# Rotary attention: the third value tile between the stacked keys and the stacked queries, and the end of the stage slot by slot

## The chip, the cores and the metric

The kernel runs as one program on the 8 cores of a Trainium2 chip. Each core computes two of the sixteen 128-token tiles of the answer, and no core talks to another. The metric is the time of the slowest core in microseconds (us) of device time. TensorE (PE in the rows) multiplies matrices; VectorE (DVE), ScalarE (ACT) and GpSimd (POOL) work element by element; SyncE (SP) issues the transfers.

## The reference

Two layers, each an attention and a mixture of experts, on x of 4 sequences x 512 tokens x 256 values in float32. The change lies in the attention of the second layer:

```python
xn = rms_norm(x, rms_w)
q, k, v = xn @ wq + bq, xn @ wk + bk, xn @ wv + bv      # 16 heads of 16 values
q, k = apply_rope(q), apply_rope(k)
scores = einsum('bshd,bthd->bhst', q, k) / sqrt(16), causal
probs = softmax(scores)
out = einsum('bhst,bthd->bshd', probs, v).reshape(B, S, 256)
x = out @ wo + bo + x
```

The mixture of experts behind it needs the whole of this x (layer norm, routing, then three products for each expert).

## The kernel before, in words

**Split numbers.** Every float32 operand of a product is held as a high part (rounded by ScalarE, `*_hi`) and a low part (the difference, `*_lo`), and `mm3` (L75 to L79) multiplies high by high, high by low and low by high: three matmuls.

**Tiles.** A core holds all 512 tokens of its sequence for the keys and values (four value tiles of 128 tokens), and two tiles of queries, called slots 0 and 1. The 16 heads are worked as four head tiles of four heads, t = 0 to 3; `LAST` is 3.

**Order of the work.** Each engine has its own list, written out by hand in the functions `gpsimd`, `scalar`, `vector` and `tensor` of `rotary_attention`, and runs it strictly in that order. Semaphores (`wait_ge`, `then_inc`) tie the lists together. Nothing else sets the order.

**The start of the heads.** TensorE projects keys and queries. VectorE turns them by the rotary tables, ScalarE rounds them, VectorE forms the low parts (L1272, L1301). `keys_stacked(0)` and `queries_stacked(0)` (L1455, L1456) multiply them by a selecting matrix, so that four heads lie in separate rows. `values(2)` (L1426, L1427 for the bias, then six matmuls of L77 to L79) is the third value tile; `values(3)` the fourth. ScalarE and VectorE then write `a_q_stack` from PSUM (L1166, L1309), one masked copy per head, and only then can `scores(0, 0)` (L1481) begin.

**A head tile.** Scores for the row maxima (L1481, VectorE takes the maxima, L1319), scores again with keys in the rows (`keys`, L1505 and L1508), ScalarE's exponential into `a_prob` (L1178), and the weighted sum of the values (L1519). The sums over keys come out in a row of the same product; ScalarE copies it to `a_o_raw` (L1185).

**The end.** For head tile 3 the sums are spread by TensorE (`sums_last`, L1544), VectorE takes the reciprocal (L1352) and multiplies (`a_o_t`, L1355), ScalarE rounds to `a_o_hi` (L1190), and VectorE forms `a_o_lo` (L1360), once for each slot: this is part `LAST` (slot 0) and part `LAST + 1` (slot 1). `projected(k, i)` multiplies head tile k of slot i by wo (`mm3`), four head tiles into one bank for each slot. VectorE's `added(slot)` (L1394) adds the bank to the residual in `xo`. The low parts of head tiles 0 to 2 are formed by GpSimd (`low`, L1113).

**Other work in the same lists.** The weights of the next mixture of experts lie in a ring of chunks of 128x768. ScalarE rounds a chunk in one instruction of L164, and GpSimd forms its low part in six pieces of 128x128 (L170). These stand between the steps of the attention. `keep_clock` (L86) are matmuls whose result nobody reads.

Of the kernel before, what the change touches and what calls it, by code (L numbers as in the profile page):

```python
# [14 lines left out]
f32 = mybir.dt.float32  # L15
# [3 lines left out]
ALU = mybir.AluOpType  # L19
# [944 lines left out]
def top_route(sb, s, n):  # L964
# [15 lines left out]
    def vector(dve, step, logits, side, meanwhile):  # L980
# [51 lines left out]
TILE_STEP = tuple(slice(a, b + 1, b - a) for a, b in OWN)  # L1032
A1_SEMS = ("x_in stats moments var_eps ln_var rstd0 chain xr xhat xsum xT_psum xT_hi xT_lo "
           "k_psum q_psum v_psum v_sb k_prod q_prod k_rot q_rot k_hi q_hi rot_lo ks_psum ks qs_psum qs_act qs_dve "
           "score_psum max parts mT_psum mT mT_dve key_psum prob ot_psum o_raw picked residual sum_psum recip inv_psum o_t o_hi o_lo o_lo_last wo_psum x_out")


def first_query(j):
# [4 lines left out]
def rotary_attention(nc, ctx, kept, x, xo, psum, con, conb, s, weights, stream):  # L1043
# [52 lines left out]
    def gpsimd(pool):  # L1096
        pool.wait_ge(s["xhat"], 1)
        pool.tensor_tensor(xhat[:, :, :], xhat[:, :, :], x[:, :, :], ALU.add).then_inc(s["xsum"], 1)

        def residual():  # L1100
            pool.wait_ge(s["xsum"], 1)
            for q in range(NS):
                pool.tensor_scalar(pa[:, q, :], xhat[:, per_slot * q, :], pick(per_slot * q), None, ALU.mult).then_inc(s["picked"], 1)
            for q in range(NS):
                pool.tensor_scalar(pb[:, q, :], xhat[:, per_slot * q + 1, :], pick(per_slot * q + 1), None, ALU.mult).then_inc(s["picked"], 1)
            pool.wait_ge(s["picked"], 2 * NS)
            pool.tensor_tensor(pa[:, :, :], pa[:, :, :], pb[:, :, :], ALU.add).then_inc(s["picked"], 1)
            pool.wait_ge(s["picked"], 2 * NS + 1)
            pool.tensor_tensor(xo[:, :, :], pa[:, :, :], rows[:, D:2 * D].unsqueeze(1).broadcast_to([P, NS, D]), ALU.add).then_inc(s["residual"], 1)

        def low(t):
            pool.wait_ge(s["o_hi"], t + 1)
            pool.tensor_tensor(o_lo[:, t, :], o_t[t % 2][:, :], o_hi[:, t, :].bitcast(f32), ALU.subtract).then_inc(s["o_lo"], 1)  # L1113

        pool.wait_ge(s["parts"], TOPS)
        residual()
        for t in (1, 2):
            pool.wait_ge(s["parts"], TOPS * (t + 1))
            for c in range(CH0 + NEXT + 2 * t - 2, CH0 + NEXT + 2 * t):
                stream.low(pool, c, 6)  # L1120
        low(0)
        pool.wait_ge(s["parts"], NST * TOPS)
        stream.low(pool, CH0 + NEXT + 4, 6)
        low(1)
        low(2)
        stream.low(pool, CH0 + NEXT + 5, 6)

    def scalar(act):
        act.preload_act_table_set(LN_EXP_SET)
        act.wait_ge(ready["small"], 48)  # L1130
        for f in range(2):
            act.wait_ge(s["var_eps"], f + 1)
            act.activation(lnv[:, :, tiles_of(f)], ve[:, :, tiles_of(f)], ACT.Ln).then_inc(s["ln_var"], 1)
            act.wait_ge(s["ln_var"], f + 1)
            act.activation(r0[:, :, tiles_of(f)], lnv[:, :, tiles_of(f)], ACT.Exp, scale=-0.5).then_inc(s["rstd0"], 1)
            act.wait_ge(s["xT_psum"], f + 1)
            for k in range(KC):
                act.activation(xT_hi[:, k, of(f)], turned(f, k), ACT.Copy, scale=cols[:, 4 + k:5 + k]).then_inc(s["xT_hi"], 1)

        def keys_high(f):  # L1140
            act.wait_ge(s["k_rot"], f + 1)
            act.activation(krot_hi[:, of(f)], krot[:, of(f)], ACT.Copy).then_inc(s["k_hi"], 1)

        def values(m):
            act.wait_ge(s["v_psum"], m + 1)
            act.activation(vs[:, 2 * m:2 * m + 2, :, 0:DH1], v_bank(m).rearrange("p (i h v) -> p i h v", i=2, h=H1), ACT.Copy).then_inc(s["v_sb"], 1)

        keys_high(0)
        act.wait_ge(ready["pad"], 1)
        stream.high(act, CH0 + NEXT)  # L1150
        values(0)
        for c in range(CH0 + NEXT + 1, CH0 + RING - 3):
            stream.high(act, c)
        keys_high(1)
        stream.high(act, CH0 + RING - 3)
        act.wait_ge(s["q_rot"], 1)
        act.activation(qrot_hi[:, :], qrot[:, :], ACT.Copy).then_inc(s["q_hi"], 1)

        def k_stacked(t):
            act.wait_ge(s["ks_psum"], t + 1)  # L1160
            act.activation(k_stack[t % 3][:, :], stacks, ACT.Identity, bias=rope[:, R_ONES:R_ONES + 1]).then_inc(s["ks"], 1)

        def q_stacked(t):
            act.wait_ge(s["qs_psum"], t + 1)
            for hh in range(on_act(t)):
                last = act.activation(q_stack[t % 3][:, hh, :], (bank(3) if t == 0 else q_bank(t))[:, 0:TQ], ACT.Copy, scale=head(hh))  # L1166
            last.then_inc(s["qs_act"], 1)

        def maxima_turned(t):
            act.wait_ge(s["mT_psum"], t + 1)  # L1170
            for hh in range(HPT // 2):
                act.activation(max_rows(t, hh), max_turned(hh), ACT.Copy).then_inc(s["mT"], 1)

        def exps(t, u):
            act.wait_ge(s["key_psum"], NU * t + u + 1)
            if t >= 1:
                act.wait_ge(s["ot_psum"], NT * (t - 1) + KEYS[u][0] + 1)
            act.activation(prob[u][:, :], bank(4 + (NU * t + u) % KEY_BANKS), ACT.Exp, scale=0.5).then_inc(s["prob"], 1)  # L1178

        def finished_raw(part):  # L1180
            t, at = PARTS[part]
            act.wait_ge(s["ot_psum"], NT * t + NT * at.stop // TQ)
            if t >= 2:
                act.wait_ge(s["o_t"], t - 1)
            act.activation(o_raw[t % 2][:, at], outs(t, at), ACT.Copy).then_inc(s["o_raw"], 1)  # L1185

        def finished_hi(part):
            t, at = PARTS[part]
            act.wait_ge(s["o_t"], part + 1)
            act.activation(o_hi[:, t, at], o_t[t % 2][:, at], ACT.Copy).then_inc(s["o_hi"], 1)  # L1190

        k_stacked(0)
        q_stacked(0)
        k_stacked(1)
        q_stacked(1)
        values(1)
        maxima_turned(0)
        for t in range(NST):
            exps(t, 0)
            if t >= 1:  # L1200
                finished_raw(t - 1)
            exps(t, 1)
            exps(t, 2)
            if t + 2 < NST:
                k_stacked(t + 2)
            exps(t, 3)
            if t + 2 < NST:
                q_stacked(t + 2)
            else:
                stream.high(act, CH0 + RING + t - 4)  # L1210
            exps(t, 4)
            if t >= 2:
                finished_hi(t - 2)
            if t + 1 < NST:
                maxima_turned(t + 1)
            else:
                finished_raw(LAST)
            exps(t, 5)
        finished_hi(LAST - 1)
        finished_raw(LAST + 1)  # L1220
        finished_hi(LAST)
        finished_hi(LAST + 1)

    def vector(dve, add_experts):
# [118 lines left out]
        def scaled(t):  # L1343
# [2 lines left out]
                dve.wait_ge(s["o_lo"], t - 1)  # L1346
            dve.tensor_tensor(o_t[t % 2][:, :], o_raw[t % 2][:, :], spread_inv, ALU.mult).then_inc(s["o_t"], 1)

        def scaled_last(part):
            t, at = PARTS[part]  # L1350
            dve.wait_ge(s["sum_psum"], part + 1)
            dve.reciprocal(rinv[:, at], sums_at(part)).then_inc(s["recip"], 1)  # L1352
            dve.wait_ge(s["recip"], part + 1)
            dve.wait_ge(s["o_lo"], t - 1)
            dve.tensor_tensor(o_t[t % 2][:, at], o_raw[t % 2][:, at], rinv[:, at], ALU.mult).then_inc(s["o_t"], 1)  # L1355
# [11 lines left out]
        for t in range(NST):  # L1367
# [14 lines left out]
            else:  # L1382
                scaled(t - 1)
        dve.wait_ge(s["residual"], 1)
        scaled_last(LAST)
        low_last(LAST)
        scaled_last(LAST + 1)
        added(dve, 0)
        low_last(LAST + 1)
# [6 lines left out]
    def tensor(pe):  # L1396
# [149 lines left out]
        pe.wait_ge(ready["sel"], 1)  # L1546
        pe.wait_ge(s["rot_lo"], 2)
        keys_stacked(0)
        pe.wait_ge(s["rot_lo"], 3)
        queries_stacked(0)  # L1550
        values(2)
        for m in range(NU):
            scores(0, m)
            if m == 1:
# [48 lines left out]
        def projected(k, i):  # L1603

            tt = slice(i * P, (i + 1) * P)
            pe.wait_ge(*((s["o_lo"], k + 1) if k < LAST else (s["o_lo_last"], i + 1)))
            return mm3(pe, bank(2 + i)[:, 0:D], o_hi[:, k, tt], o_lo[:, k, tt], wo.hi[:, k, :], wo.lo[:, k, :], k == 0, k == LAST)

        sums_last(LAST)
        weighted(LAST, NT - 1)  # L1610
        pe.wait_ge(ready["wo"], 1)
        pe.wait_ge(s["max"], NU * NST)
        for k in range(LAST):
            for i in range(NS):
                projected(k, i)
            if k == 0:
                sums_last(LAST + 1)
        for i in range(NS):
            projected(LAST, i).then_inc(s["wo_psum"], 1)

    return {"gpsimd": gpsimd, "scalar": scalar, "vector": vector, "tensor": tensor, "added": added}
# [309 lines left out]
```

## Time and profile before

| | |
|---|---|
| median of 3 runs | 249.1 us (246.43 to 251.19) |
| profiled execution | 246.54 us |
| its span on the slowest core (core 7) | 244.3 us |
| spans of the eight cores | 241.7 to 244.3 us |
| busy share: PE, DVE, ACT, POOL | 92%, 65%, 52%, 50% |
| last chain of waits, share by engine | PE 75%, DVE 13%, ACT 3% |

A row of the timeline is one instruction, or several that follow one another: when it starts on its core, counted from the start of that core's span, how long it lasts, and in brackets how long its engine had been idle and which instruction it waited for. The granted clock is given as a share of TensorE's full 2.4 GHz. The chain of waits runs back from the last instruction; what lies beside it costs nothing.

### The profile page before, as it was taken

Reading aid. Unit: us, or ns where it says so; the run is one execution under the profiler, and the core shown is the slowest. Engines: PE = TensorE matmul, PEld = TensorE weight load, DVE = VectorE, ACT = ScalarE, POOL = GpSimd, SP = SyncE. Lnnn points to the kernel's source line nnn. Section 1 sums busy time; section 2 is a strip of 40 time slices with the busy share of each in tenths; the row PEclk is TensorE's granted clock in tenths of the full one; section 3 lists DMA queues with packets and bytes.
Section 4 is the critical chain, followed back from the end, with each engine's and each line's share of the span. In section 5 each row is a group of like instructions: output and inputs, shape, how many; then the busy total and the mean of one; then the engine's idle time right before and its main releaser. Section 6 shows DMA issues by size and latency. Waiting matters only on the chain.

```text
span 244.3 us, 4563 instructions; the slowest of 8 cores (241.7 to 244.3 us)
## 1 busy us (share of the span) xinstructions
PE 224.9 (92%) x1624; PEld 182.9 (75%) x1624; DVE 158.7 (65%) x432; ACT 127.2 (52%) x254; POOL 122.0 (50%) x145
## 2 busy tenths in 40 slices
PE   7688998799999999999897989998978999999994
PEld 3477866387788888889696745564647999999984
DVE  2879677859675656536876477874385977455572
ACT  2569874243445536344264157757625629666241
POOL 7238780200999436449002158565342569998100
PEclk9999999999999999999999599999999999999999
DMA  5999200492013333240830000000009804671001
GB/s 119 244 304 305 69 3 0 142 313 75 0 64 100 97 97 96 69 129 0 242 147 0 0 0 4 0 4 1 3 2 262 306 12 107 171 198 47 0 3 43
DMA packets 10166, 23.07 MB, mean 94 GB/s; under 512 B 2080, under 2 KB 3616, under 8 KB 10016
## 3 DMA queue, kind: packets, MB, share of 16 engines
q1 hardware_dynamic: 10144, 22.79, 31.5%
q8 instruction: 13, 0.21, 0.4%
q14 instruction: 9, 0.07, 0.1%
HBM read 22.52 MB, written 0.26 MB: 93 GB/s over the span
## 4 chain that ended last, share of the span: by engine, by line
PE 75%; DVE 13%; DMA 3%; ACT 3%; issue 2%; SPq 1%; POOL 0%; DVEq 0%; ACTq 0%
PE psum L77 20%; PE psum L78 18%; PE psum L79 18%; DMA a_cols<-in_cols 3%; PE psum L1481 3%; PE psum L1519 2%; PE psum L1505 2%; DVE psum L1319 2%; PE psum L533 2%; PE psum L1508 1%; DVE x_st L705 1%; DVE a_rinv L1352 1%; PE psum L843 1%; PE psum L86 1%; PE psum L549 1%
## 5 line engine op out<-in xcount | busy, mean ns | idle before, releaser
L170 POOL TENSOR_TENSOR ring_lo<-ring_raw,ring_hi 128x128 fp32r<-128x128 f32 (+2 forms) x101 | 84.8, 872 | 56.3 <-ACT ring_hi L164 24.1
L77 PE MATMUL psum<-x_xT_hi,ring_hi 128*128 128x256 f32 (+1 forms) x166 | 54.4, 328 | 0.0
L78 PE MATMUL psum<-x_xT_lo,ring_hi 128*128 128x256 f32 (+1 forms) x166 | 53.5, 322 | 0.0
L79 PE MATMUL psum<-x_xT_hi,ring_lo 128*128 128x256 f32 (+1 forms) x166 | 53.5, 322 | 0.0
L751 DVE TENSOR_TENSOR x_gat<-psum,x_sil 128x256 f32<-128x256 f32 (+1 forms) x41 | 21.5, 527 | 30.2 <-PE psum L79 29.5
L671 ACT ACTIVATE x_sil<-psum 128x256 f32<-128x256 f32 (+1 forms) x41 | 19.0, 468 | 33.9 <-PE psum L79 32.6
L164 ACT ACTIVATE ring_hi<-ring_raw 128x768 fp32r<-128x768 f32 x41 | 33.7, 844 | 3.0 <-DMA ring_raw<-in_f 3.0
L77 PEld LDWEIGHTS psum<-x_xT_hi,ring_hi 128*128 128x128 f32 x166 | 31.2, 188 | 2.8 <-issue 0.2
L79 PEld LDWEIGHTS psum<-x_xT_hi,ring_lo 128*128 128x128 f32 x166 | 31.2, 188 | 2.8
L77 PE MATMUL psum<-ring_hi,x_h_hi 128*128 128x256 f32 x114 | 32.6, 286 | 0.3 <-DVE x_h_lo L775 0.2
L78 PEld LDWEIGHTS psum<-x_xT_lo,ring_hi 128*128 128x128 f32 x166 | 31.2, 188 | 2.2
L78 PE MATMUL psum<-ring_lo,x_h_hi 128*128 128x256 f32 x114 | 31.9, 280 | 0.0
L79 PE MATMUL psum<-ring_hi,x_h_lo 128*128 128x256 f32 x114 | 31.8, 279 | 0.0
L692 ACT ACTIVATE x_h_hi<-psum 128x256 fp32r<-128x256 f32 (+1 forms) x38 | 18.0, 474 | 13.8 <-DVE psum L785 13.8
L785 DVE TENSOR_TENSOR psum<-psum,x_gat 128x256 f32<-128x256 f32 (+1 forms) x38 | 20.5, 540 | 5.3 <-PE psum L883 3.3
L77 PEld LDWEIGHTS psum<-ring_hi,x_h_hi 128*128 128x128 f32 x114 | 21.4, 188 | 1.6 <-DVE x_h_lo L775 0.7
L78 PEld LDWEIGHTS psum<-ring_lo,x_h_hi 128*128 128x128 f32 x114 | 21.4, 188 | 0.5
L775 DVE TENSOR_TENSOR x_h_lo<-psum,x_h_hi 128x256 fp32r<-128x256 f32 (+1 forms) x38 | 20.1, 529 | 2.4 <-ACT x_h_hi L692 2.0
L79 PEld LDWEIGHTS psum<-ring_hi,x_h_lo 128*128 128x128 f32 x114 | 21.5, 188 | 0.0
L1319 DVE CUSTOM_DVE_ANT_0 psum<-psum,conb 128x512 f32<-128x512 f32 (+1 forms) x32 | 17.3, 579 | 6.4 <-PE psum L1481 6.3
L1178 ACT ACTIVATE a_prob<-psum 128x512 f32<-128x512 f32 x24 | 14.2, 598 | 8.0 <-PE psum L1508 7.9
L1481 PE MATMUL psum<-a_k_stack,a_q_stack 128*128 128x512 f32 (+1 forms) x32 | 10.8, 415 | 1.1 <-ACT a_q_stack L1166 0.7
(313 smaller groups left out, 410.6 us busy)
## 6 DMA issues: line engine op xcount, KB each, us to landing
ring_raw<-in_f SPq DMA_DIRECT2D x41, 384.0 KB, 5.7
l_w_raw<-in_w SPq DMA_DIRECT2D x1, 1024.0 KB, 6.9
l_rope<-in_rope SPq DMA_DIRECT2D x1, 836.5 KB, 10.7
con<-in_con SPq DMA_DIRECT2D x1, 528.5 KB, 9.9
x<-in_x SPq DMA_DIRECT2D x2, 256.0 KB, 3.5
a_w_raw<-in_w SPq DMA_DIRECT2D x1, 512.0 KB, 7.7
l_sel_raw<-in_stack SPq DMA_DIRECT2D x1, 512.0 KB, 8.7
l_wo_raw<-in_wo SPq DMA_DIRECT2D x1, 512.0 KB, 9.7
```

Source lines behind the costliest of these rows:

```text
L77: pe.matmul(out, w_hi, x_hi, start=first, stop=False, skip_group_check=True)
L78: pe.matmul(out, w_hi, x_lo, start=False, stop=False, skip_group_check=True)
L79: return pe.matmul(out, w_lo, x_hi, start=False, stop=last, skip_group_check=True)
L164: act.activation(self.of(c).hi[:, :], self.of(c).raw[:, :], ACT.Copy).then_inc(self.s["high"], 1)
L170: last = pool.tensor_tensor(self.of(c).lo[:, part], self.of(c).raw[:, part], self.of(c).hi[:, part].bitcast(f32), ALU.subtract)
L671: act.activation(sil[c % DEEP][:, :], gate_at(c), ACT.Silu).then_inc(s["silu"], 1)
L692: act.activation(h_hi[c % HB][:, :], h_of(c), ACT.Copy).then_inc(s["h_hi"], 1)
L751: dve.tensor_tensor(gat[c % NG][:, :], up_at(c), sil[c % DEEP][:, :], ALU.mult).then_inc(s["gated"], 1)
L775: dve.tensor_tensor(h_lo[c % HB][:, :], h_of(c), h_hi[c % HB][:, :].bitcast(f32), ALU.subtract).then_inc(s["h_lo"], 1)
L785: dve.tensor_tensor(h_of(c), weights, gat[c % NG][:, :], ALU.mult).then_inc(s["scaled"], 1)
L1319: last = dve.tensor_tensor_reduce(score, score, later, 1.0, -BIG, ALU.add, ALU.max, mx[:, slot, h:h + 1])
L1481: last = pe.matmul(out[:, e, :], q_stack[t % 3][:, h, slot * P:(slot + 1) * P], k_stack[t % 3][:, 0:seen], start=(e == 0), stop=True, skip ...
```

## The change

1. **TensorE, start of the heads**: `values(2)` moves from behind `queries_stacked(0)` to ahead of it, with nothing added or removed.
2. **VectorE, the end**: the reciprocal is split off the scaling. The order of slot 0 and slot 1 was reciprocal, scaling, low part, reciprocal, scaling; it becomes reciprocal, scaling, reciprocal, scaling. The low part of slot 0 leaves VectorE.
3. **GpSimd** forms the low part of slot 0 as its last instruction of the attention. So that it is free by then, the six pieces of the last ring chunk move ahead of the low parts of head tiles 1 and 2.
4. **ScalarE** rounds that chunk (L164) ahead of the second exponential of head tile 3, where it stood ahead of the fifth.
5. **TensorE, the end**: the projections of slot 0 are finished first (head tiles 1, 2, 3), then those of slot 1. Before, head tiles 1 and 2 of both slots stood ahead of head tile 3 of either.

```diff
@@ gpsimd
         pool.wait_ge(s["parts"], NST * TOPS)
         stream.low(pool, CH0 + NEXT + 4, 6)
+        stream.low(pool, CH0 + NEXT + 5, 6)
         low(1)
         low(2)
-        stream.low(pool, CH0 + NEXT + 5, 6)
+        t, at = PARTS[LAST]
+        pool.wait_ge(s["o_hi"], LAST + 1)
+        pool.tensor_tensor(o_lo[:, t, at], o_t[t % 2][:, at], o_hi[:, t, at].bitcast(f32), ALU.subtract).then_inc(s["o_lo_first"], 1)
@@ scalar, in the loop over t
             if t >= 1:
                 finished_raw(t - 1)
+            if t == LAST:
+                stream.high(act, CH0 + RING - 1)
             exps(t, 1)
...
-            else:
-                stream.high(act, CH0 + RING + t - 4)
+            elif t < LAST:
+                stream.high(act, CH0 + RING - 2)
@@ vector
+        def inverse_last(part):
+            dve.wait_ge(s["sum_psum"], part + 1)
+            dve.reciprocal(rinv[:, PARTS[part][1]], sums_at(part)).then_inc(s["recip"], 1)
+
         def scaled_last(part):
             t, at = PARTS[part]
-            dve.wait_ge(s["sum_psum"], part + 1)
-            dve.reciprocal(rinv[:, at], sums_at(part)).then_inc(s["recip"], 1)
...
         dve.wait_ge(s["residual"], 1)
+        inverse_last(LAST)
         scaled_last(LAST)
-        low_last(LAST)
+        inverse_last(LAST + 1)
         scaled_last(LAST + 1)
         added(dve, 0)
         low_last(LAST + 1)
@@ tensor
         keys_stacked(0)
+        values(2)
         pe.wait_ge(s["rot_lo"], 3)
         queries_stacked(0)
-        values(2)
...
-            pe.wait_ge(*((s["o_lo"], k + 1) if k < LAST else (s["o_lo_last"], i + 1)))
+            pe.wait_ge(*((s["o_lo"], k + 1) if k < LAST else (s["o_lo_last" if i else "o_lo_first"], 1)))
...
-        for k in range(LAST):
-            for i in range(NS):
+        projected(0, 0)
+        projected(0, 1)
+        sums_last(LAST + 1)
+        for i in range(NS):
+            for k in range(1, LAST):
                 projected(k, i)
-            if k == 0:
-                sums_last(LAST + 1)
-        for i in range(NS):
             projected(LAST, i).then_inc(s["wo_psum"], 1)
```

TensorE's list at the start of the heads, from the stacked keys to the first scores; before:

```order
L1455 MATMUL psum<-a_krot_hi,l_sel 128x512
L1456 MATMUL psum<-a_krot_lo,l_sel 128x512
L1455 MATMUL psum<-a_qrot_hi,l_sel 128x256
L1456 MATMUL psum<-a_qrot_lo,l_sel 128x256
L1455 MATMUL psum<-a_qrot_hi,l_sel 128x256
L1456 MATMUL psum<-a_qrot_lo,l_sel 128x256
L1426 MATMUL psum<-l_bv_hi,l_ones 128x256
L1427 MATMUL psum<-l_bv_lo,l_ones 128x256
L77 MATMUL psum<-l_w_hi,a_xT_hi 128x256
...
L1481 MATMUL psum<-a_k_stack,a_q_stack 128x512 x2
```

With the change:

```order
L1463 MATMUL psum<-a_krot_hi,l_sel 128x512
L1464 MATMUL psum<-a_krot_lo,l_sel 128x512
L1434 MATMUL psum<-l_bv_hi,l_ones 128x256
L1435 MATMUL psum<-l_bv_lo,l_ones 128x256
L77 MATMUL psum<-l_w_hi,a_xT_hi 128x256
...
L1463 MATMUL psum<-a_qrot_hi,l_sel 128x256
L1464 MATMUL psum<-a_qrot_lo,l_sel 128x256
L1463 MATMUL psum<-a_qrot_hi,l_sel 128x256
L1464 MATMUL psum<-a_qrot_lo,l_sel 128x256
L1489 MATMUL psum<-a_k_stack,a_q_stack 128x512 x2
```

The eight matmuls of the third value tile (two of the bias, six of the product; the rows left out are more of the same) went from the place between the stacked queries and the first scores to the place between the stacked keys and the stacked queries.

VectorE's list at the end of the attention, from the first reciprocal of slot 0 to the first statistics of the expert stage; before:

```order
L1352 RECIPROCAL a_rinv<-psum 128x128
L1355 TENSOR_TENSOR a_o_t<-a_o_raw,a_rinv 128x128
L1360 TENSOR_TENSOR a_o_lo<-a_o_t,a_o_hi 128x128
L1352 RECIPROCAL a_rinv<-psum 128x128
L1355 TENSOR_TENSOR a_o_t<-a_o_raw,a_rinv 128x128
L1394 TENSOR_TENSOR xo<-xo,psum 128x256
L1360 TENSOR_TENSOR a_o_lo<-a_o_t,a_o_hi 128x128
L705 BN_STATS x_st<-xo 128x6
```

With the change:

```order
L1356 RECIPROCAL a_rinv<-psum 128x128
L1362 TENSOR_TENSOR a_o_t<-a_o_raw,a_rinv 128x128
L1356 RECIPROCAL a_rinv<-psum 128x128
L1362 TENSOR_TENSOR a_o_t<-a_o_raw,a_rinv 128x128
L1402 TENSOR_TENSOR xo<-xo,psum 128x256
L1367 TENSOR_TENSOR a_o_lo<-a_o_t,a_o_hi 128x128
L705 BN_STATS x_st<-xo 128x6
```

The low part of slot 0 is gone, so the second reciprocal stands right behind the first scaling; the addition of slot 0 (`xo<-xo,psum`) still stands ahead of the low part of slot 1.

GpSimd's list at the end of the attention, with numbers of buffers; what goes and what comes:

```order
 L1113 TENSOR_TENSOR a1_o_lo<-a1_o_t0,a1_o_hi 128x256
 L170 TENSOR_TENSOR ring6_lo<-ring6_raw,ring6_hi 128x128 x6
+L170 TENSOR_TENSOR ring7_lo<-ring7_raw,ring7_hi 128x128 x6
 L1113 TENSOR_TENSOR a1_o_lo<-a1_o_t1,a1_o_hi 128x256
 L1113 TENSOR_TENSOR a1_o_lo<-a1_o_t0,a1_o_hi 128x256
-L170 TENSOR_TENSOR ring7_lo<-ring7_raw,ring7_hi 128x128 x6
+L1129 TENSOR_TENSOR a1_o_lo<-a1_o_t1,a1_o_hi 128x128
 L637 CAST e1_router<-e1_router_raw 128x2x16
 L639 TENSOR_TENSOR e1_router<-e1_router_raw,e1_router 128x2x16
```

The six pieces of chunk 7 went ahead of two low parts of the attention, and the new last instruction is the low part of slot 0, half as wide as the others.

## Rows read from the trace of the kernel before

**Rows 1.** Spans and mean granted TensorE clock of three of the eight cores.
```profile
core 2: 244.0 us, clock 0.985
...
core 4: 242.3 us, clock 0.990
...
core 7: 244.3 us, clock 0.986
```

**Rows 2.** Chain of waits of the page, core 7, shares by engine.
```profile
PE 75%; DVE 13%; DMA 3%; ACT 3%; issue 2%; SPq 1%; POOL 0%; DVEq 0%; ACTq 0%
```

**Rows 3.** Stretch, length, busy us (count) PE PEld DVE ACT POOL, clock, DMA; cores 7, 4.
```profile
133.40:140.40 7.00, 7.00 (x25) 5.63 (x24) 3.39 (x9) 1.31 (x3) 1.79 (x1) 0.51 0.00 0
...
133.40:140.40 7.00, 6.02 (x33) 4.43 (x32) 5.31 (x18) 3.55 (x8) 2.23 (x1) 1.00 0.00 0
```

**Rows 4.** Timeline of core 4: start us, length us, engine, line, operation, [idle before].
```profile
132.84 0.39 PE L1455 MATMUL psum<-a_qrot_hi,l_sel 128*128 128x256 f32 x1 [1.48 <-DVE a_qrot_lo L1301]
...
133.50 0.38 PE L1426 MATMUL psum<-l_bv_hi,l_ones 1*128 1x256 f32 x1
...
133.61 0.84 ACT L1166 ACTIVATE a_q_stack<-psum,l_rope 128x256 fp32r<-128x256 f32 x2 [0.71 <-PE psum L1456]
...
134.75 0.63 PE L1481 MATMUL psum<-a_k_stack,a_q_stack 128*128 128x512 f32 x2
...
172.83 0.49 PE L1544 MATMUL psum<-a_o_raw,l_rope 128*128 128x128 f32 x2 [0.19 <-ACT a_o_raw L1185]
```

**Rows 5.** Timeline of core 7, the same operations.
```profile
132.40 0.39 PE L1455 MATMUL psum<-a_qrot_hi,l_sel 128*128 128x256 f32 x1 [1.47 <-DVE a_qrot_lo L1301]
...
134.95 1.05 PE L1481 MATMUL psum<-a_k_stack,a_q_stack 128*128 128x512 f32 x2
...
175.00 0.49 PE L1544 MATMUL psum<-a_o_raw,l_rope 128*128 128x128 f32 x2 [0.19 <-ACT a_o_raw L1185]
```

**Rows 6.** Timeline of core 7, last head tile.
```profile
169.95 0.60 ACT L1178 ACTIVATE a_prob<-psum 128x512 f32<-128x512 f32 x1
...
171.60 0.48 PE L1505 MATMUL psum<-a_q_stack,a_k_stack 128*128 128x512 f32 x1
...
172.05 0.85 ACT L164 ACTIVATE ring_hi<-ring_raw 128x768 fp32r<-128x768 f32 x1
```

**Rows 7.** Timeline of core 7, end of the attention.
```profile
175.60 0.96 DVE L1352 RECIPROCAL a_rinv<-psum 128x128 f32<-128x128 f32 x1 [2.23 <-PE psum L1544]
175.82 0.73 POOL L1113 TENSOR_TENSOR a_o_lo<-a_o_t,a_o_hi 128x256 fp32r<-128x256 f32 x1 [1.33 <-ACT a_o_hi L1190]
...
176.51 2.64 POOL L170 TENSOR_TENSOR ring_lo<-ring_raw,ring_hi 128x128 fp32r<-128x128 f32 x6
...
176.59 0.53 DVE L1355 TENSOR_TENSOR a_o_t<-a_o_raw,a_rinv 128x128 f32<-128x128 f32 x1
176.65 0.38 PE L1544 MATMUL psum<-a_o_raw,l_rope 128*128 128x128 f32 x2
...
177.15 0.31 ACT L1190 ACTIVATE a_o_hi<-a_o_t 128x128 fp32r<-128x128 f32 x1 [0.89 <-DVE a_o_t L1355]
...
177.50 0.51 DVE L1360 TENSOR_TENSOR a_o_lo<-a_o_t,a_o_hi 128x128 fp32r<-128x128 f32 x1 [0.38 <-ACT a_o_hi L1190]
...
177.93 0.94 DVE L1352 RECIPROCAL a_rinv<-psum 128x128 f32<-128x128 f32 x1
...
178.91 0.40 DVE L1355 TENSOR_TENSOR a_o_t<-a_o_raw,a_rinv 128x128 f32<-128x128 f32 x1
...
179.23 0.41 DVE L1394 TENSOR_TENSOR xo<-xo,psum 128x256 f32<-128x256 f32 x1
...
179.68 0.29 DVE L1360 TENSOR_TENSOR a_o_lo<-a_o_t,a_o_hi 128x128 fp32r<-128x128 f32 x1
...
180.03 0.38 PE L77 MATMUL psum<-l_wo_hi,a_o_hi 128*128 128x256 f32 x1 [1.24 <-DVE a_o_lo L1360]
...
180.68 0.42 DVE L1394 TENSOR_TENSOR xo<-xo,psum 128x256 f32<-128x256 f32 x1
```

More of the change, by code:

```diff
@@ L1034 @@
            "k_psum q_psum v_psum v_sb k_prod q_prod k_rot q_rot k_hi q_hi rot_lo ks_psum ks qs_psum qs_act qs_dve "
-           "score_psum max parts mT_psum mT mT_dve key_psum prob ot_psum o_raw picked residual sum_psum recip inv_psum o_t o_hi o_lo o_lo_last wo_psum x_out")
+           "score_psum max parts mT_psum mT mT_dve key_psum prob ot_psum o_raw picked residual sum_psum recip inv_psum o_t o_hi o_lo o_lo_first o_lo_last wo_psum x_out")
 def first_query(j):
```

## The prediction

> **What bounds the kernel now.** I read the page first, then the cores, the windows and the timeline. In the chain of waits TensorE holds 75% and VectorE 13% [rows 2]. GpSimd and the transfers are beside it, so what the change is worth is read from the places where TensorE stands still. Two of them are touched.
>
> The first is the start of the heads. TensorE has stacked the keys and waits 1.48 us for the low part of the turned queries, on core 4 until 132.84; it stacks the queries, works off the third value tile from 133.50 and starts the scores at 134.75, while ScalarE writes the stacked queries from 133.61 for 0.84 us [rows 4]. The second is the end of the attention, where TensorE is idle for 1.24 us ahead of slot 1's last product [rows 7].
>
> The cores differ more than either. The longest spans are those of cores 7 (244.3) and 2 (244.0), with mean clocks of 0.986 and 0.985; core 4, the longest of those whose clock did not drop here, has 242.3 and 0.990 [rows 1]. The difference lies at the first place: from 133.4 to 140.4 core 7 had a granted clock of 0.51, so practically the lower level, 1.2 of 2.4 GHz, and core 4 had 1.00 [rows 3]. What TensorE did before was the same on both: it stood still for 1.47 and 1.48 us. From the first stacked-query matmul to the slot 0 sums core 4 took 172.83 - 132.84 = 39.99 us [rows 4] and core 7 took 175.00 - 132.40 = 42.60 us [rows 5]. **A drop costs 2.61 us**, and by the core's position it makes that core the last.
>
> The profiled execution took 246.54 us, 2.24 more than its span. It lies at the lowest of the three runs (246.43); their median, 249.1, is 2.6 above it. I make the sum against 246.54 and come back to that difference.
>
> **Part one, the value tile.** Nothing is added. On core 4 the tile takes 134.75 - 133.50 = 1.25 us, less than the wait of 1.48 that it now lies in, so the stacked queries still start at 132.84. The scores are then held by ScalarE's copies: 133.61 + 0.84 = 134.45, and about 0.05 for the semaphore gives 134.50 where 134.75 stood [rows 4]. **Gain 0.25 us** at full clock: the tile was nearly hidden under those copies, and what is late next is ScalarE. On core 7, where the tile ran at the lower clock, scores began 134.95 - 132.40 = 2.55 us after the stacked queries [rows 5] against 134.50 - 132.84 = 1.66: a gain of 0.89. Where the clock drops only later, as on a core that finished the tile before the drop, it is again 0.25. No DMA and no other queue is passed, and the tile's reader on ScalarE comes after the fourth tile anyway.
>
> **The clock at that place.** One standstill of 1.48 us becomes two: 1.48 - 1.25 = 0.23 ahead of the stacked queries, and 134.50 - 133.50 = 1.00 behind them, together 1.23. The nearest standstill in the trace is that of 1.24 at the end [rows 7], which no core answered with a drop; that of 1.47 and 1.48 was followed by one on cores 7 and 2, not on core 4. The new total lies beside the harmless one, and the tile stands between its two pieces. So I take it that the drop goes on all cores, worth on the slowest core 244.3 - 242.3 = 2.0 us, since core 4 is last then. Bounds: 0 if it stays, 2.0 if it goes.
>
> **Part two, ScalarE's chunk.** The 128x768 copy (0.85 us) now stands ahead of the second exponential of the last head tile, at 169.95. That delays it to about 170.8 and its end, with its 0.60, to 171.4; the key scores that need its bank start at 171.60 [rows 6]. The cover is 0.2 us. ScalarE's total is unchanged, and the copy is gone from 172.05, so the fifth exponential comes earlier. **Cost 0**; if the cover fails, at most the copy's own 0.85 less the 0.2, once.
>
> **Part three, GpSimd.** Its pieces of the last chunk took 2.64 us from 176.51 [rows 7]. Now they start with the moved copy, about 170.8, and end about 173.4. The low parts of head tiles 1 and 2 follow; the latter is as before at 175.82 to 176.55. GpSimd is free for slot 0's low part. No transfer depends on it.
>
> **Part four, the end, slot by slot on core 7** [rows 7]. The slot 0 reciprocal starts at 175.60 and the scaling at 176.59, as before. The scaling took 0.53 beside GpSimd's pieces; the second one took 0.40. With the pieces gone I take 0.40: it ends at 176.99 (bounds 0.29, the shortest two-input row of that width, and 0.53). ScalarE starts 0.03 later: 177.02 to 177.33. GpSimd takes over 0.06 later. A piece of 128x128 took 2.64 / 6 = 0.44; with 0.46 the low part ends at 177.85 (bounds 0.29, as VectorE, and 0.73, GpSimd's row of twice the width). TensorE has done head tiles 1 and 2 of slot 0 by then, starts at 177.90, and 180.68 - 180.03 = 0.65 later the bank can be added: 178.55.
>
> VectorE's second reciprocal is no longer behind a low part. It is held by the slot 1 sums: 176.65 + 0.38 = 177.03, start 177.07 instead of 177.93. The scaling follows after 178.91 - 177.93 = 0.98, at 178.05, and ends at 178.45; ScalarE's rounding ends at 178.79. In VectorE's queue the addition of slot 0 stands ahead of the low part: 178.55 to 178.96, overlapped by about 0.06 by the next, so the low part starts at 178.90 instead of 179.68. TensorE's six matmuls of slot 1, at 0.12 each from 178.3, are done by 179.0, before they could hold it up. **Gain 0.78 us.** With both slow ends (0.53 and 0.73) the addition starts at 178.95 and the low part at 179.30: 0.38. With both fast ends it is ScalarE's rounding that holds, and 0.97 come out. All that follows, the second addition, the statistics and SyncE's loads, hangs on this end and moves along.
>
> Here a page speaks against the change. A 128x128 low part takes VectorE 0.29 us [rows 7], GpSimd's piece 0.44, a ratio of 1.5. The Trainium skill (GPSIMD Engine Reference, Engine selection) advises VectorE for elementwise work, GpSimd being about twice as slow with two inputs; by that the low part would take an estimated 0.58 and the gain at the end would be 0.66.
>
> **The sum.** Core 4 is last with 242.3 - 0.25 - 0.78 = 241.3 of span; with 2.24 around it 243.5 us. Two of the three runs shown lay 2.6 and 4.7 above the profiled one; a median of three will hold part of such scatter, and I add 1.0, two fifths of what the median of before had: **244.5 us**.
>
> **The rivals.**
> *The drop stays* on a core at the back. For it: 1.23 is hardly less than 1.24, and the start of the heads has further short waits behind it. Against: neither of the two pieces reaches 1.24 by itself. Core 7 then has 244.3 - 0.89 - 0.78 = 242.6, core 2 with a later drop 244.0 - 0.25 - 0.78 = 243.0: 245.2 us, with the same 1.0 on top 246.2.
> *The end gives nothing.* GpSimd is late with slot 0's low part, and as the addition stands in VectorE's queue ahead of slot 1's low part, both slots wait. It decides once GpSimd starts 0.8 us later than 177.39. Against it: over 1 us of slack in its list. The drop gone, 242.3 - 0.25 = 242.05 and 244.3 us; with the 1.0, 245.3.
> *Slower.* The new standstill of 1.00 behind the stacked queries, in front of ScalarE's copies, brings a drop of its own after one that had come from the projections before: the last core pays 2.61 twice. 244.3 - 0.25 - 0.78 + 2.61 = 245.9, 248.1 us. It decides as soon as one back core spends about 14 us at the lower level instead of 7. For it: other runs of before did lie by 2.6 and 4.7 higher, as one or two more drops would. Against: no core of the profiled execution shows a second drop in the attention.
>
> **Chances.** Forecast 0.5, the drop stays 0.28, the end gives nothing 0.1, slower 0.12. The range runs from 243.0 (0.97 instead of 0.78 at the end, no scatter, and the 0.3 by which like runs differ) to 248.1, the slower case. About 2% is what a measurement of this kernel tells from no change, that is 5 us. The forecast is 1.2% and the rival with the drop 0.5% under 246.54, so nearly all cases are within it; only the scatter leads out: faster 0.08, same 0.88, slower 0.04.
>
> **What would show it.** Part one: the scores 1.66 us after the first stacked-query matmul on every core, and two idle times of 0.2 and 1.0 in place of 1.48. The clock: 1.00 on all cores in the seven microseconds that follow. Part two: L1505 of the last tile not waiting for the second exponential. Parts three and four: GpSimd's 128x128 low part right behind ScalarE's rounding, the second reciprocal at 1.47 us after the first instead of 2.33, the last product's start 0.8 us nearer to the first reciprocal. I am wrong if the clock still drops on a back core, or if the slot 0 addition comes later than slot 1's rounding and holds its low part.

## The result, and the profile after

The changed kernel took 244.43 us (median of 6 runs, 243.56 to 268.47), the kernel before 247.76 in runs on the same chip. The ratio is 0.992 (95% interval 0.989 to 0.9945): about 0.8% faster, which is under 2%, but the interval does not reach 1. The ratio, and the counts and mean spans further down, leave out disturbed runs such as that of 268.47, in which four cores had a granted clock of 0.81; the medians hold them, and so 244.43 / 247.76 is less than 0.992. The five others of the changed kernel lie at 243.56 to 244.95 us (median 244.02), and 60 later runs of the kernel before have medians of 246.04 to 246.16 us. The forecast was 244.5 us.

The profiled execution took 243.66 us, against 246.54 before. Its cores (span, mean granted clock), which answer to [rows 1]:

```profile
core 0: 240.9 us, clock 0.998
core 1: 239.6 us, clock 0.998
core 2: 239.7 us, clock 0.997
core 3: 240.4 us, clock 0.992
core 4: 239.2 us, clock 1.000
core 5: 240.7 us, clock 0.993
core 6: 241.6 us, clock 0.984
core 7: 240.0 us, clock 0.999
```

The longest span fell from 244.3 to 241.6 us. One core is last again, and again it is the one with the lowest clock. The page's chain of waits has the same shape as [rows 2], a little more TensorE:

```profile
PE 76%; DVE 13%; ACT 4%; DMA 2%; issue 2%; SPq 1%; POOL 0%; DVEq 0%; ACTq 0%
```

The start of the heads on core 6, from the timeline (start, length, engine, line, operation, [idle before]); it answers to [rows 4]:

```profile
130.50 0.38 PE L1434 MATMUL psum<-l_bv_hi,l_ones 1*128 1x256 f32 x1
...
131.63 0.28 PE L79 MATMUL psum<-l_w_hi,a_xT_lo 128*128 128x256 f32 x1
...
132.04 0.38 PE L1463 MATMUL psum<-a_qrot_hi,l_sel 128*128 128x256 f32 x1
...
132.82 0.84 ACT L1169 ACTIVATE a_q_stack<-psum,l_rope 128x256 fp32r<-128x256 f32 x2 [0.71 <-PE psum L1464]
...
133.71 0.73 PE L1489 MATMUL psum<-a_k_stack,a_q_stack 128*128 128x512 f32 x2 [0.93 <-ACT a_q_stack L1169]
```

The value tile lies in the wait. The scores follow the first stacked-query matmul after 133.71 - 132.04 = 1.67 us, where it was 1.91. TensorE stands still twice, for 132.04 - (131.63 + 0.28) = 0.13 us ahead of the stacked queries and for 0.93 us behind them, waiting for ScalarE's copies. The two scores now take 0.73 us, not 0.63: a tenth is given back.

What followed on core 6, and on core 3 in its middle stretch (columns as in [rows 3]):

```profile
134.00:136.00 2.00, 2.00 (x8) 1.44 (x8) 1.41 (x4) 0.00 (x0) 0.82 (x1) 0.71 0.00 0
136.00:138.00 2.00, 2.00 (x8) 1.67 (x6) 1.21 (x3) 0.69 (x1) 0.00 (x0) 0.50 0.00 0
138.00:140.00 2.00, 1.39 (x8) 1.06 (x8) 1.50 (x9) 1.43 (x4) 0.00 (x0) 0.94 0.00 0
```

```profile
136.00:138.00 2.00, 1.83 (x12) 1.37 (x11) 1.47 (x5) 1.25 (x3) 0.00 (x0) 1.00 0.00 0
```

So the clock (0.71, 0.50, 0.94) dropped on core 6, for 3.4 us in all; before, it was 6.8 us on cores 2, 6 and 7. From the stacked queries to the slot 0 sums core 6 took 41.00 us and the seven others 39.83 to 39.88; before it was 42.55 to 42.60 on the three with the drop and 39.99 to 40.03 on the five without. **From the one profiled execution to the other the drop's price went from 2.6 to 1.1 us, the number of cores from three to one, and the undropped path lost 0.15.** Two executions can't show that this is more than chance; e1, e2 and e5 bear on it.

The end on core 6, which answers to [rows 7]:

```profile
167.83 0.85 ACT L164 ACTIVATE ring_hi<-ring_raw 128x768 fp32r<-128x768 f32 x1
...
168.56 1.63 ACT L1181 ACTIVATE a_prob<-psum 128x512 f32<-128x512 f32 x3
...
169.63 0.48 PE L1513 MATMUL psum<-a_q_stack,a_k_stack 128*128 128x512 f32 x1
...
173.04 0.49 PE L1552 MATMUL psum<-a_o_raw,l_rope 128*128 128x128 f32 x2 [0.19 <-ACT a_o_raw L1188]
...
173.63 0.96 DVE L1356 RECIPROCAL a_rinv<-psum 128x128 f32<-128x128 f32 x1 [2.23 <-PE psum L1552]
173.85 0.73 POOL L1113 TENSOR_TENSOR a_o_lo<-a_o_t,a_o_hi 128x256 fp32r<-128x256 f32 x1 [1.76 <-ACT a_o_hi L1193]
...
174.62 0.29 DVE L1362 TENSOR_TENSOR a_o_t<-a_o_raw,a_rinv 128x128 f32<-128x128 f32 x1
...
174.95 0.31 ACT L1193 ACTIVATE a_o_hi<-a_o_t 128x128 fp32r<-128x128 f32 x1 [0.65 <-DVE a_o_t L1362]
...
175.10 0.96 DVE L1356 RECIPROCAL a_rinv<-psum 128x128 f32<-128x128 f32 x1 [0.19 <-PE psum L1552]
...
175.34 0.46 POOL L1129 TENSOR_TENSOR a_o_lo<-a_o_t,a_o_hi 128x128 fp32r<-128x128 f32 x1 [0.75 <-ACT a_o_hi L1193]
...
175.85 0.38 PE L77 MATMUL psum<-l_wo_hi,a_o_hi 128*128 128x256 f32 x1
...
176.10 0.34 DVE L1362 TENSOR_TENSOR a_o_t<-a_o_raw,a_rinv 128x128 f32<-128x128 f32 x1
...
176.47 0.31 ACT L1193 ACTIVATE a_o_hi<-a_o_t 128x128 fp32r<-128x128 f32 x1 [1.21 <-DVE a_o_t L1362]
176.51 0.42 DVE L1402 TENSOR_TENSOR xo<-xo,psum 128x256 f32<-128x256 f32 x1
...
176.85 0.28 DVE L1367 TENSOR_TENSOR a_o_lo<-a_o_t,a_o_hi 128x128 fp32r<-128x128 f32 x1
...
177.19 0.39 PE L77 MATMUL psum<-l_wo_hi,a_o_hi 128*128 128x256 f32 x1
...
177.85 0.42 DVE L1402 TENSOR_TENSOR xo<-xo,psum 128x256 f32<-128x256 f32 x1
```

The second reciprocal starts 1.47 us after the first (2.33 before). Slot 1's last product starts 177.19 - 173.63 = 3.56 us after it, where it was 180.03 - 175.60 = 4.43. From the sums (173.04) to the second addition 4.81 us pass on all cores, 5.67 to 5.70 before: 0.87 us gained.

### The profile page after: what moved, and what is told of

Read it like the earlier page. It is cut to its first block, busy times and chain, and to the rows that moved or that the text cites. A ratio compares the mean times of both kernels' runs of the same rounds, so it can differ in the third digit from the quotient of the medians.

```text
span 241.6 us, 4558 instructions; the slowest of 8 cores (239.2 to 241.6 us)
## 1 busy us (share of the span) xinstructions
PE 223.9 (93%) x1619; PEld 183.4 (76%) x1624; DVE 157.9 (65%) x431; ACT 127.1 (53%) x254; POOL 122.4 (51%) x146
## 4 chain that ended last, share of the span: by engine, by line
PE 76%; DVE 13%; ACT 4%; DMA 2%; issue 2%; SPq 1%; POOL 0%; DVEq 0%; ACTq 0%
PE psum L77 20%; PE psum L78 18%; PE psum L79 18%; PE psum L1489 3%; PE psum L1527 2%; DMA con<-in_con 2%; PE psum L1513 2%; DVE psum L1324 2%; PE psum L533 2%; PE psum L1516 1%; PE psum L86 1%; ACT a_q_stack L1169 1%; DVE x_st L705 1%; PE psum L843 1%; PE psum L549 1%
## 5 line engine op out<-in xcount | busy, mean ns | idle before, releaser
L164 ACT ACTIVATE ring_hi<-ring_raw 128x768 fp32r<-128x768 f32 x41 | 33.6, 842 | 4.5 <-DMA ring_raw<-in_f 4.5
```

The lines of the kernel that those rows point to most:

```text
L164: act.activation(self.of(c).hi[:, :], self.of(c).raw[:, :], ACT.Copy).then_inc(self.s["high"], 1)
```

## The experiments

Each was measured beside the kernel before. "Low-clock" counts the executions of a core whose mean clock was at most 0.9875: in the profiled runs these are the cores with a drop at the start of the heads, or with one of 6.8 us at the very start. The count is a stand-in: only one execution of each kernel was profiled, and a core with a single drop of 3.4 us, wherever it lies, has a mean clock above that line. The slowest core's span is a mean over the runs.

| kernel | median us | ratio (95%) | low-clock | slowest core |
|---|---|---|---|---|
| before, three sets | 246.04 to 246.16 | 1 | 170 of 464 | 244.0 |
| change | 244.43 | 0.992 (0.989 to 0.9945) | 10 of 40 | 242.1 |
| change again | 244.63 | 0.992 (0.989 to 0.995) | 14 of 56 | 242.4 |
| e1 value tile only | 245.38 | 0.997 (0.9955 to 0.9985) | 21 of 96 | 243.3 |
| e2 end only | 245.17 | 0.997 (0.995 to 0.999) | 42 of 96 | 243.3 |
| e3 change, filled | 243.31 | 0.989 (0.987 to 0.991) | 3 of 48 | 241.4 |
| e4 before, filled | 244.48 | 0.994 (0.992 to 0.996) | 2 of 48 | 242.4 |
| e6 low part on VectorE | 244.88 | 0.995 (0.992 to 0.997) | 15 of 64 | 242.8 |
| e7 GpSimd late | 246.78 | 1.002 (1.000 to 1.004) | 47 of 96 | 244.6 |
| e8 copy late | 244.89 | 0.995 (0.993 to 0.997) | 23 of 72 | 242.7 |
| e9 start 6 | 243.29 | 0.987 (0.984 to 0.990) | 0 of 40 | 241.1 |
| e10 start 4 | 242.65 | 0.986 (0.983 to 0.9885) | 0 of 48 | 240.5 |
| e11 start 5 | 243.18 | 0.9875 (0.985 to 0.990) | 0 of 48 | 241.0 |

**e1 and e2: the two halves.** e1 is the kernel before with part one of the diff alone:

```diff
         keys_stacked(0)
+        values(2)
         pe.wait_ge(s["rot_lo"], 3)
         queries_stacked(0)
-        values(2)
```

e2 is the changed kernel with this piece undone.

> Only the move of the third value tile; the end of the attention is as before. Both theories expect the scores 1.67 us after the first stacked-query matmul instead of 1.91, and 39.87 instead of 40.02 us from there to the slot 0 sums on a core at full clock: 0.15 us. Theory A (the split standstill makes the drop of the granted clock rarer or shorter): at most 2 of 8 cores with a drop near 131 to 141, each of 3.4 us and 1.1 us of cost, where before had 3 of 6.8 us and 2.6; the whole kernel 1 to 1.5 us faster than before, ratio 0.994 to 0.996. Theory B (the change left the drop as it was, and the one profile with a short drop is chance): drops of 6.8 us and 2.6 us on about 3 of 8 cores, ratio 0.999, the difference of 0.15 us and no more.

> Only the end: reciprocals without a low part between, GpSimd's low part of slot 0, slot 0 projected first, the chunk's copy earlier; the value tile stands behind the stacked queries as before. Both theories expect 4.80 us from the slot 0 sums to the second addition instead of 5.68, and 40.02 from the first stacked-query matmul to the sums. Theory A: the drop is as in before, 6.8 us long on about 3 of 8 cores, and the kernel is 0.9 us faster, ratio 0.9965. Theory B: the same, and the changed kernel is not clearly faster than this one (within 0.2 us).

e1: sums after 39.87 us on undropped cores, the 0.15 again; end as before (5.68). Its core 4 took 42.42, and the windows from 134 to 142 show the long form of the drop:

```profile
134.00:136.00 2.00, 2.00 (x7) 1.12 (x7) 1.41 (x4) 0.00 (x0) 0.76 (x1) 0.50 0.00 0
136.00:138.00 2.00, 2.00 (x7) 1.61 (x7) 0.76 (x2) 0.28 (x1) 0.00 (x0) 0.50 0.00 0
138.00:140.00 2.00, 2.00 (x11) 1.63 (x9) 1.04 (x3) 1.11 (x3) 0.00 (x0) 0.50 0.00 0
```

So the moved tile does not rule the long drop out. e2: 40.01 and 4.81; its cores 0, 2 and 5 took 42.55 to 42.60. Each half is worth 0.7 us of the slowest core: e2 has 0.87 on every core and its drops stay (44% low-clock); e1 has only 0.15 and takes the rest from rarer or shorter drops (22% of cores low-clock, 34 to 38% in the sets of before). Their sum, 1.4, and the 1.6 to 1.9 of the whole are not told apart by these intervals.

**e3 and e4: no standstill.** Matmuls whose result nobody reads fill the wait, in the changed kernel behind the stacked queries (four), in the kernel before ahead of them (six):

```diff
 # e3, changed kernel
         queries_stacked(0)
+        keep_clock(pe, bank(4), *spare, 4)
 # e4, kernel before
         keys_stacked(0)
+        keep_clock(pe, misc, *spare, 6)
         pe.wait_ge(s["rot_lo"], 3)
```

> The changed kernel with four matmuls of 128x512 that nobody reads, 0.22 us each, in the standstill of 0.93 us behind the stacked queries. Both theories expect the scores still 1.67 us after the first stacked-query matmul. Theory A (the standstill is what the drop follows): no core drops there, q to sums 39.8 to 39.9 us on all eight; the slowest core 0.5 to 1.1 us faster than in the changed kernel, ratio to before 0.986 to 0.990. Theory B (the drop has another cause than these standstills, such as the load of the die): drops as in the changed kernel, ratio 0.992.

> The kernel before with six matmuls of 128x512 that nobody reads in its standstill of 1.48 us ahead of the stacked queries; the value tile and the end are as before. Theory A: no core drops, q to sums 40.0 us on all eight, the scores 1.91 us after the first stacked-query matmul, and the kernel is 2 us faster than before, ratio 0.991 to 0.993, as much as the changed kernel. Theory B: 3 of 8 cores still drop, ratio 1.00.

In neither does a core drop here: sums after 39.85 to 39.88 us on all eight in e3, 39.99 to 40.03 in e4, where 0.17 us of standstill are left. The fill in e3, core 0:

```profile
132.15 0.84 ACT L1169 ACTIVATE a_q_stack<-psum,l_rope 128x256 fp32r<-128x256 f32 x2 [0.71 <-PE psum L1464]
132.18 0.81 PE L86 MATMUL psum<-conb 128*128 128x512 bf16 x3
133.04 0.73 PE L1489 MATMUL psum<-a_k_stack,a_q_stack 128*128 128x512 f32 x2
```

In the profiled executions of e9 to e11, which hold the same fill as e3, no core drops there either: none of 40 cores with the standstill filled, against 6 of 16 with the standstill of before (before, e2) and 9 of 48 with the moved tile alone (the change, e1, e5 to e8). So the standstill of TensorE is what the drop needs; it is not enough for one, as most cores that stood still did not drop. e4 alone is worth 1.5 us without moving anything (2 were expected), and e3 takes about 0.7 to 1.0 more off the slowest core than the change, which is what its drops still cost. Of the five low-clock executions left one was profiled, core 7 of e4, and its drop of 6.8 us lay at the start of the program. The scores' 0.73 us stayed although TensorE was busy up to 0.05 us before them; the 0.1 is not from the standstill, and its cause stays open.

**e5: the change once more**, for the share of drops.

> The changed kernel once more, beside the parts. Theory A (the value tile's move makes the drop of the granted clock rarer or shorter, and the two parts add up): the tile alone gave 0.72 us in the mean and the end alone 0.71, so 1.4 us together, ratio 0.994, with a mean clock under 0.988 on 20 to 25% of the cores. Theory C (the parts do more together than apart, as the first profile's 2.9 us could be read): ratio 0.992 or less, and such clocks on 10% of the cores or fewer.

Again one core, 6, with 3.4 us and 41.00 us to the sums, and the same ratio. Over both sets 24 of 96 executions are low-clock, and their span is 242.2 on average where it was 243.7. With e1, e6 and e8, which have the same two standstills at the heads, it is 83 of 328 (25%); in before and e2 it is 212 of 560 (38%). The drop is rarer, and in the profiled executions mostly short.

**e6: slot 0's low part back on VectorE**, the rest as changed.

```diff
 gpsimd
-        t, at = PARTS[LAST]
-        pool.wait_ge(s["o_hi"], LAST + 1)
-        pool.tensor_tensor(o_lo[:, t, at], o_t[t % 2][:, at], o_hi[:, t, at].bitcast(f32), ALU.subtract).then_inc(s["o_lo_first"], 1)
 vector
         scaled_last(LAST)
+        low_last(LAST)
         inverse_last(LAST + 1)
 tensor
-            pe.wait_ge(*((s["o_lo"], k + 1) if k < LAST else (s["o_lo_last" if i else "o_lo_first"], 1)))
+            pe.wait_ge(*((s["o_lo"], k + 1) if k < LAST else (s["o_lo_last"], i + 1)))
```

> The changed kernel with slot 0's low part on VectorE again, between the first scaling and the second reciprocal; GpSimd's pieces of the chunk stay ahead, slot 0 is still projected first. Theory A (what counts is that VectorE's second reciprocal is not queued behind rounding and low part): the second reciprocal starts 1.9 us after the first instead of 1.47, and 5.2 us pass from the slot 0 sums to the second addition, 0.4 more than in the changed kernel. Rival (the gain came from VectorE's scaling no longer running beside GpSimd's pieces): 4.8 to 4.9 us, as in the changed kernel.

From sums to second addition 5.12 us, 0.31 more than the change. On core 4:

```profile
174.94 0.31 ACT L1190 ACTIVATE a_o_hi<-a_o_t 128x128 fp32r<-128x128 f32 x1 [0.65 <-DVE a_o_t L1359]
175.28 0.29 DVE L1364 TENSOR_TENSOR a_o_lo<-a_o_t,a_o_hi 128x128 fp32r<-128x128 f32 x1 [0.38 <-ACT a_o_hi L1190]
175.49 0.95 DVE L1353 RECIPROCAL a_rinv<-psum 128x128 f32<-128x128 f32 x1
```

VectorE is quicker (0.29 against GpSimd's 0.46) but waits 0.38 us for the rounding with the second reciprocal queued behind. Two places were not tried: the low part on VectorE behind the second reciprocal (on core 6 of the change that reciprocal ends at 175.10 + 0.96 = 176.06, later than GpSimd's low part at 175.80, so the estimate is that it would be slower), and TensorE's order of the projections (part five of the change), which no run undoes by itself.

**e7: GpSimd late.** Its six pieces again behind the low parts of head tiles 1 and 2, so the new low part of slot 0 comes behind them.

```diff
-        stream.low(pool, CH0 + NEXT + 5, 6)
         low(1)
         low(2)
+        stream.low(pool, CH0 + NEXT + 5, 6)
```

> The changed kernel with GpSimd's six pieces of the last chunk between the low part of head tile 2 and that of slot 0, so that slot 0's low part comes about 1.8 us later. Theory A (slot 0's addition stands in VectorE's queue ahead of slot 1's low part, so a late GpSimd holds both slots): 6.4 to 6.6 us from the slot 0 sums to the second addition, 1.7 more than in the changed kernel and 0.8 more than before; the kernel is 0.7 us faster or slower than before by no more than the tile's part allows, ratio 1.000 to 1.003. Rival (slot 1's chain hides it): 4.8 to 5.0 us.

This makes real the "end gives nothing" rival, and worse. On core 0:

```profile
173.69 2.63 POOL L170 TENSOR_TENSOR ring_lo<-ring_raw,ring_hi 128x128 fp32r<-128x128 f32 x6
...
173.76 0.53 DVE L1362 TENSOR_TENSOR a_o_t<-a_o_raw,a_rinv 128x128 f32<-128x128 f32 x1
...
176.28 0.45 POOL L1129 TENSOR_TENSOR a_o_lo<-a_o_t,a_o_hi 128x128 fp32r<-128x128 f32 x1
...
176.78 0.38 PE L77 MATMUL psum<-l_wo_hi,a_o_hi 128*128 128x256 f32 x1 [1.87 <-POOL a_o_lo L1129]
...
177.44 0.42 DVE L1402 TENSOR_TENSOR xo<-xo,psum 128x256 f32<-128x256 f32 x1 [1.84 <-PE psum L79]
```

From sums to second addition 6.58 to 6.60 us on five cores: 1.8 lost against the change, 0.9 against before. TensorE now stands still for 1.87 us, and on cores 1, 3 and 7 (6.71 to 6.75 us) a second drop of 3.4 us follows, from 178.4 to 180.0 on. Core 3:

```profile
178.00:180.00 2.00, 1.99 (x9) 0.98 (x8) 1.74 (x7) 0.41 (x2) 0.00 (x0) 0.64 0.00 0
180.00:182.00 2.00, 2.00 (x6) 0.76 (x5) 1.36 (x7) 0.41 (x2) 0.00 (x0) 0.51 0.61 135
```

A new standstill made a new drop, on three of eight cores. They are the three that had also dropped at the start of the heads in this execution; why these is open.

**e8: ScalarE's copy late**, in its old place; GpSimd's pieces stay ahead in its list.

```diff
-            if t == LAST:
-                stream.high(act, CH0 + RING - 1)
             exps(t, 1)
...
-            elif t < LAST:
-                stream.high(act, CH0 + RING - 2)
+            else:
+                stream.high(act, CH0 + RING + t - 4)
```

> The changed kernel with ScalarE's copy of the last chunk back ahead of the fifth exponential of head tile 3; GpSimd's order stays changed, so its six pieces begin about 2.2 us later. Theory A (the copy's place is hidden both ways): 39.87 us from the first stacked-query matmul to the slot 0 sums and 4.8 us from there to the second addition, as in the changed kernel; ratio 0.992 to 0.994. Rival (the copy's earlier place is what frees GpSimd in time for slot 0's low part): 5.0 us or more from the sums to the second addition.

4.95 us from sums to second addition: the early copy is worth 0.15 us. It costs nothing where it stands: from the stacked queries to the sums undropped cores took 39.86 to 39.90 us here and 39.83 to 39.88 in the change. Core 4 had a drop of 6.8 us at the heads and took 42.41 to the sums.

**Which cores drop.** Many cores also have a drop that begins in the first 15 us of the program. The pages of the slowest cores show the granted clock in 40 equal slices of the span (tenths, 9 is 90% or more), core 7 of before and then core 6 of the change, which has both drops:

```profile
PEclk9999999999999999999999599999999999999999
```

```profile
PEclk9799999999999999999999799999999999999999
```

On core 6 the early one, from 8 to 12 us, reads (columns as in [rows 3]):

```profile
8.00:10.00 2.00, 1.79 (x10) 1.79 (x11) 1.31 (x4) 1.27 (x3) 0.84 (x1) 0.64 1.10 352
10.00:12.00 2.00, 2.00 (x11) 1.94 (x11) 1.67 (x4) 1.06 (x2) 1.88 (x4) 0.51 0.98 320
```

In before and e2 the two drops exclude one another: none of the eight cores with the early one dropped at the heads, and six of the eight without it did, each for 6.8 us. With the moved tile (the change, e1, e5 to e8) six of 23 cores with the early drop dropped again, each for 3.4 us, and three of 25 without it, two of them for 6.8. So which core drops at the heads, and for how long, goes with what happened at the start of the program. How, no run shows. The slowest core of the change pays both, 0.9 and 1.1 us, where that of before pays 2.6.

**e9, e10, e11: also the start of the program.** Half of the cores in e3 still have a drop of 3.4 us at 8 to 12 us (mean span 240.8 against 239.9 of cores without one). TensorE waits there for a table, 1.97 us on core 6 of the change, behind three unread matmuls. e3 with six, four and five:

```diff
         pe.wait_ge(s["zeroed"], 1)
-        keep_clock(pe, bank(7), at[0][:, 0, :], at[0][:, 0:4, :], 3)
+        keep_clock(pe, bank(7), at[0][:, 0, :], at[0][:, 0:4, :], 4)
```

> The changed kernel with the standstill behind the stacked queries filled, and three more unread matmuls of 128x512 in float32 (0.74 us each) in TensorE's first wait of 2.4 us at 6 us. Theory A (each drop follows a standstill): no core has the drop at 8 to 12 us that about half of the cores had in every kernel so far, and none at 131 to 141; every core at a mean clock of 0.997 or more, the slowest core 0.9 us faster than with the first filling alone, ratio to before 0.985. Theory B: the early drop is part of the start and stays on half of the cores, ratio 0.989.

> The changed kernel with the standstill behind the stacked queries filled, and one more unread matmul of 128x512 (0.74 us) in TensorE's first wait instead of three, which ended 0.5 to 0.8 us too late. Theory A (a standstill is what a drop follows, and a filler costs nothing as long as it ends before the wait does): the early drop on fewer than half of the cores, and cores at full clock end at 240.0 and not at 240.65; the mean of the slowest cores 240.9 to 241.3. Rival (any filler there costs its own time): 240.2 or more for the cores at full clock.

> The same with two more unread matmuls, to end at about 7.7 us, shortly before the first wait's end at 8.1 to 8.5. Theory A: no early drop on any core, and cores at full clock end at 240.0 to 240.2; the mean of the slowest cores is 240.7, 0.4 us better than with three more, ratio to before 0.986. Rival: 240.4 or more for the cores at full clock.

No core of any profiled run of the three dropped, at the start or at the heads. With six the unread matmuls end after the table has come, and every core pays for them: the cores without a drop have 240.65 us. With four they have 240.1, still 0.2 more than in e3, and with five, which I had expected to be the best, 240.4. **e10 has the lowest time, 242.65 us, ratio 0.986**, faster than both kernels; against e9 and e11 the intervals overlap. The first matmuls behind that wait on core 6, in the change and then in e10:

```profile
8.21 1.70 PE L473 MATMUL psum<-con,a_xhat 128*128 128x128 f32 x8 [1.97 <-DMA con<-in_con]
```

```profile
8.39 1.09 PE L473 MATMUL psum<-con,a_xhat 128*128 128x128 f32 x8 [0.24 <-DMA con<-in_con]
```

## Why the prediction was right, and where it was wrong

The time came out at 244.43 for 244.5, but one step failed and three terms were mis-sized. That the total was met is luck: two of the errors, of 0.8 and 1.0 us, cancelled.

- **Part one, timing.** Right in what holds it: the scores came 1.67 us after the stacked queries (forecast 1.66), held by ScalarE. The term was 0.25 and measured 0.15 in the change, e1 and e5: the two scores take 0.73 instead of 0.63 us.
- **The clock: this step failed.** "I take it that the drop goes on all cores" rested on 1.23 us of standstill in two pieces being less than a harmless 1.24. The pieces measured 0.13 and 0.93, 1.06 in all, so still less than that, and yet core 6 dropped in the profiled run and in e5, and 24 of 96 executions of a core were low-clock. The slowest core of the change was such a one in all five runs counted. What decides is not to be read from one length: before, equal standstills of 1.47 and 1.48 had dropped one core and not another. The moved tile makes the drop rarer and mostly shorter and does not remove it; e3 and e4 show what does. The prediction also left out the drops at the start of the program: that core 4 did not drop at the heads went with its having dropped at 9 us.
- **The scatter of 1.0.** This term measured nothing: over 60 more runs the kernel before has medians of 246.04 to 246.16, under the 246.54 that the sum started from. It only made up for the drop that stayed. The drop that stays cost 1.1 us instead of 2.6 in seven of the nine drops seen there in kernels with the moved tile, so the slowest core fell to 242.1 on average and not to the 241.3 of the sum, a difference of 0.8. The rival "the drop stays" (245.2, or 246.2) had the mechanism right and its price too high, since it left the 2.61 unchanged.
- **Part two.** Cost 0, right: behind the copy the second to fourth exponentials ran from 168.56, so the second was over, by its 0.60, at about 169.2, and the key scores (L1513, 169.63) stood 173.04 - 169.63 = 3.41 us ahead of the sums, as before (175.00 - 171.60 = 3.40). Its benefit, 0.15 us (e8), I had not put in as its own term.
- **Parts three and four.** GpSimd's 0.46 and the second reciprocal's 1.47 us are as forecast; its low part ended 2.17 us after the first reciprocal (2.25 forecast), and slot 1's last product was 0.87 nearer (0.8 forecast). The term of 0.78 measured 0.87 since the scaling took 0.29, the lower bound, and not the 0.40 taken. Slot 1's low part began at 176.85. ScalarE's rounding ended at 176.47 + 0.31 = 176.78, and low parts that waited only for a rounding began 0.03 to 0.04 behind it (177.50 in [rows 7], 175.28 in e6); the addition ended at 176.93, and VectorE's next instruction starts up to 0.08 before the end of the one ahead (in e6 at 175.49, where the low part ended at 175.57). So the addition in the queue held the low part, as the sum had it, but only by some 0.03 us; the prediction had named this as a sign of being wrong, against its own sum.
- **The page's rule.** GpSimd took 0.46 us where VectorE takes 0.29, a ratio of 1.6. The Trainium skill (GPSIMD Engine Reference, Engine selection) has about 2 for two inputs and advises VectorE. In direction the trace agrees, in size the measured 1.6 decides. e6 followed that advice and took 0.31 us longer to the second addition, as VectorE's queue, not the duration, sets the end.
- **"Slower".** No core of the change paid two drops at the heads. e7 shows that the mechanism exists, at the end of the attention, once a standstill of 1.87 us is made.

## What to carry to other kernels

Price a standstill of TensorE by its own length and by the clock drop that may follow, which here cost 1.1 or 2.6 us and hit only some of the cores: since the slowest core counts, one drop in eight is enough. Look at the granted clock of every core over the whole span: here an earlier drop and a later one went together. Here a shorter wait made the drop rarer, and only a filled one had none; the fill must end before the wait does. Give an operation at the end of a stage to the engine whose list is free, not to the one that does it fastest, and move that engine's other work out of the way first (without that, e7 lost 1.8 us).

## What the runs showed of the hardware

- Wherever a core was at the lower clock, the stretch lasted 3.4 or 6.8 us, but for those at the program's end; at the start of the heads they cost 1.1 and 2.6 us. There they came behind standstills of 0.93 to 1.48 us, on one to three of eight cores that had all stood still alike, and on none where the wait was filled.
- In [rows 7] the scaling and the low part of VectorE took 0.53 and 0.51 us beside GpSimd's pieces; with them gone the scaling took 0.29, and the low part took 0.29 in e6. e7 brought the pieces back beside the scaling, and it took 0.53 again. The Trainium skill (SBUF — State Buffer, SBUF: two separate sides) says that VectorE with two SBUF inputs and GpSimd reading there exclude one another for a whole instruction. The trace agrees as far as it goes: the extra 0.24 us is less than one of GpSimd's pieces of 0.44.
